# An eight-core transformer layer with one list of jobs per engine, low-rank q, k and v, and casting transfers

## The edit

Each engine has a list of its own (PE_ORDER, ACT_ORDER, DVE_ORDER, POOL_ORDER). The embedding's weight and bias are centred and turned once, and multiplied with wq, wk and wv into g of 76 rows; q, k and v are then products of g and the gathered embedding rows, scaled by their own rstd. The row variance is the quadratic form of these rows with the gram matrix of the centred embedding. The first 128 columns of wq and wk are loaded ahead of the rest. The scores are fp32 products over the 32 partitions of a head against k with the other half zeroed, and no q or k goes through device memory; the maxima of a pair are one reduction. POOL takes 1/sum. The product with v takes its operands in the other order and leaves its result transposed, so the head norm is a column scaling there. The high parts of w13 and w2 are loaded a second time from device memory by casting DMAs that POOL issues, and POOL subtracts them in pieces of one row block.

```diff
-WARM_UPS = [9, 10, 3]
-KEEP_UPS = 4
-BUSY_PAIRS = (0, 7, 8, 10, 13, 14, 15)
...
+WARM_UPS = 34
+G_COLS = [[(0, 128), (128, 256), (256, 512)], [(0, 128), (128, 256), (256, 512)], [(0, 256), (256, 512)]]
...
+PARTS = [(0, 4), (4, 8), (8, KF)]
+NORMS = [(0, 0, 2), (0, 2, 2), (1, 0, 2), (1, 2, 1), (1, 3, 1)]
...
+PE_ORDER = [('WU', 0), ('ET', 0), ('GM', 0), ('VT', 0), ('GW', (0, 0, 0)), ('QF', 0), ('GW', (0, 0, 1)), ('GW', (1, 0, 0)), ('GW', (1, 0, 1)), ('GW', (0, 1, 0)), ('GW', (0, 1, 1)), ('GW', (1, 1, 0)), ('GW', (1, 1, 1)), ('EM', 0), ('EM', 1), ('VS', 0), ('GW', (0, 2, 0)), ('GW', (0, 2, 1)), ('GW', (1, 2, 0)), ('QK', 0), ('QK', 1) ...
+POOL_ORDER = [('LN', 0), ('HI', 0), ('RS', 0), ('HI', 1), ('HI', 2), ('RS', 1), ('QE', 2), ('RS', 2), ('RS', 3), ('QE', 3), ('LO', (0, 0)), ('RS', 4), ('LO', (0, 1)), ('RS', 5), ('HI', 3), ('HI', 4), ('LO', (0, 2)), ('RS', 6), ('LO', (0, 3)), ('LO', (1, 0)), ('RS', 7), ('LO', (1, 1)), ('RS', 8), ('MS', 0), ('LO', (1, 2)), ('LO', (1, 3)), ('LO', (2, 0)), ('LO', (2, 1)), ('RS', 9), ('RS', 10), ('HI', 5), ('MS', 1), (' ...
+FILL = {('SQ', 1): 2, ('DT', 2): 1, ('QK', 3): 3, ('S', 13): 1, ('S', 9): 2, ('DT', 14): 3, ('WO', (1, 0)): 1, ('DT', 3): 1, ('SQ', 3): 1, ('SQ', 0): 1, ('SQ', 2): 2, ('S', 14): 1, ('DT', 8): 1, ('U3', (1, 2, 0)): 1, ('S', 12): 1}
...
+            load_part(0, wq_t, 0)
+            load_part(1, wk_t, 0)
...
-            for n, src in enumerate((wq_t, wk_t, wv_t)):
-                sp.dma_start(wqkv[:, n, :, :], src.rearrange("(k p) e -> p k e", p=P)).then_inc(w_in[n], 16)
...
-            def load_q(i, c):
...
-            def load_k(c):
...
-            def store_parts(c):
-
-                sp.wait_ge(qk_lo_ok, 2 * (c + 1))
-                sp.dma_start(scratch[c], qk_parts[:, c % 2, :, :].bitcast(F32)).then_inc(qk_stored[c], 16)
...
+            for part in (1, 2):
+                load_part(0, wq_t, part)
+                load_part(1, wk_t, part)
...
+            for n in range(2 * NC):
+                sp.dma_start(w13_piece(w13, n), w13_piece(w13_t.rearrange("(k p) f -> p k f", p=P), n)).then_inc(w13_in[n], 16)
...
+                elif kind == "RS":
+                    pool.wait_ge(exp_ok, 4 * (n + 1))
+                    us = slice(2 * n, 2 * n + 2)
+                    pool.tensor_tensor(ratio[:, us], sums[:, us, 1], minus_one[:, :], ALU.pow).then_inc(rs_ok, 1)
+                elif kind == "LO":
+                    m, k = n
+                    pool.wait_ge(w13_in[m], 16)
+                    pool.wait_ge(hi_in[m], 16)
+                    raw, high, low = (w13_piece(w, m)[:, k, :] for w in (w13, w13_hi, w13_lo))
+                    pool.tensor_tensor(low, raw, high.bitcast(F32), ALU.subtract).then_inc(lo_ok, 1)
...
+                elif kind == "HI":
+                    pool.wait_ge(w_in[2][1], 16)
+                    pool.dma_start(w13_piece(w13_hi, n), w13_piece(w13_t.rearrange("(k p) f -> p k f", p=P), n)).then_inc(hi_in[n], 16)
...
+                    pool.dma_start(w2_hi(k0, k1), w2_t.rearrange("(k p) d -> p k d", p=P)[:, k0:k1, :]).then_inc(hi2_in[n], 16)
...
+                elif kind == "US":
+                    i, c0, chunks = NORMS[n]
+                    act.wait_ge(av_done, NCH * i + c0 + chunks)
+                    need(act, ssq_done, 0 if i == 0 else 1 if n == 2 else 2)
+                    activation(u_sq[:, c0 * P:(c0 + chunks) * P], bank[AV_BANKS[n]][:, c0 % 2 * P:(c0 % 2 + chunks) * P], ACT.Square).then_inc(u_sq_ok, 1)
...
-                elif kind == "FS" and n % 2 == 0:
-                    act.wait_ge(w13_in[n // 2], 16)
-                    activation(w13_part(w13_hi, n), w13_part(w13_raw, n), ACT.Copy).then_inc(w13_hi_ok[0], 1)
...
+                if kind == "EC":
+                    dve.wait_ge(emb_w_in, 32)
+                    step(vec.bn_stats(stats_e[:, :], emb_w[:, :]))
+                    step(vec.bn_aggr(mv_e[:, :], stats_e[:, :]))
+                    vec.tensor_scalar(emb_c[:, :], emb_w[:, :], mv_e[:, 0:1], None, ALU.subtract).then_inc(emb_c_ok, 1)
...
+                    step(vec.tensor_tensor(prod[:, :, :], bank[FIXED_BANKS["QF", 0]][:, 0:TT * E1].rearrange("p (i e) -> p i e", i=TT), vecs[:, :, :], ALU.mult))
+                    step(vec.tensor_reduce(var_eps[:, :], prod[:, :, :], AX.X, ALU.add))
+                    vec.tensor_scalar(var_eps[:, :], var_eps[:, :], 0.0, EPS, ALU.max, ALU.add).then_inc(var_ok, 1)
...
+                        vec.tensor_scalar(vs[:, i, :], vecs[:, i, :], rstd[:, i:i + 1], None, ALU.mult).then_inc(vs_ok, 1)
...
+                            vec.tensor_scalar(k_split[:, n, a, :], b[1][:, 0:T], half_mask[:, a:a + 1], None, ALU.mult).then_inc(k_split_ok, 1)
...
                 elif kind == "MAX":
                     dve.wait_ge(scored, n + 1)
-                    vec.tensor_reduce(neg_max[:, n, :], b[0][:, :].rearrange("p (a t) -> p a t", a=2), AX.X, ALU.max,
-                                      negate=True).then_inc(max_ok, 1)
...
+                    vec.tensor_reduce(neg_max[:, 2 * n:2 * n + 2, :].rearrange("p u a -> p (u a)"), scores[n % 2][:, :].rearrange("p (a t) -> p a t", a=4),
+                                      AX.X, ALU.max, negate=True).then_inc(max_ok, 1)
...
-                    o = attn[:, heads, :]
-                    dve.wait_ge(rms_ok, 2 * i + half + 1)
-                    vec.tensor_tensor(o, o, rms[:, i, heads].unsqueeze(2).to_broadcast([P, HH, VD]), ALU.mult).then_inc(attn_ok, 1)
...
+                    vec.scalar_tensor_tensor(out=ms[:, i, heads], in0=b[0][:, T:T + chunks * HC], scalar=1.0 / VD, in1=ms[:, i, heads],
+                                             op0=ALU.mult, op1=ALU.add).then_inc(ms_ok, 1)
...
+                    vec.tensor_tensor(a_t[:, c0:c0 + chunks, :].rearrange("p k t -> p (k t)"), bank[AV_BANKS[n]][:, c0 % 2 * P:(c0 % 2 + chunks) * P],
+                                      rms_wide[:, 0:chunks * P], ALU.mult).then_inc(a_t_ok, 1)
...
+                for _ in range(FILL.get((kind, n), 0)):
+                    matmul(b[0][:, :], wq_high[:, 0:P], wq_high, start=True, stop=True)
...
+                elif kind == "GM":
+                    pe.wait_ge(emb_ct_ok, 1)
                     for k in range(KD):
-                        last = transpose(b[0][:, k * P:(k + 1) * P], x[:, n, k * P:(k + 1) * P], ident[:, :])
-                    last.then_inc(x_turned, 1)
...
+                        last = matmul(b[0][:, i * E1:(i + 1) * E1], vec_t[:, i, :], gram[:, :], start=True, stop=True)
...
+                        last = matmul(b[0][0:E1, 0:c1 - c0], emb_ct[:, k, :], wqkv[:, m, k, c0:c1], start=(k == 0), stop=(k == KD - 1))
...
-                        for k in range(KD):
-                            last = matmul(b[a][:, 0:T], wqkv[:, a, k, n * P:(n + 1) * P], x_t[:, k, :],
-                                          start=(k == 0), stop=(k == KD - 1))
...
+                    matmul(b[1][:, 0:T], g[:, 1, n * P:(n + 1) * P], vs_all, start=True, stop=True).then_inc(k_done, 1)
+                    matmul(b[0][:, 0:T], g[:, 0, n * P:(n + 1) * P], vs_all, start=True, stop=True).then_inc(q_done, 1)
...
-                    matmul(b[0][:, :], q_stack[0:SR, hd, :], k_stack[0:SR, hd, :], start=True, stop=True).then_inc(scored, 1)
+                    i, m = divmod(n, HH)
...
+                    for s in range(2):
+                        rows = slice((2 * m + s) % HC * VD, ((2 * m + s) % HC + 1) * VD)
+                        last = matmul(b[s][:, :], q_all[rows, c, i * P:(i + 1) * P], k_split[rows, c, :, :].rearrange("p a t -> p (a t)"),
+                                      start=True, stop=True)
...
-                    for _ in range(KEEP_UPS if n not in BUSY_PAIRS else 0):
-
-                        matmul(b[0][:, NORM_W:2 * NORM_W], w13_hi[:, 0, 0:P], w13_hi[:, 0, 0:NORM_W], start=True, stop=True)
...
+                    for j in range(TT):
+                        for r in range(HC):
+                            hd, rows = HC * c + r, slice(r * VD, (r + 1) * VD)
+                            last = matmul(b[0][rows, c % 2 * P:(c % 2 + 1) * P], v[:, j, hd * VD:(hd + 1) * VD], d_t[:, (2 * n + r // 2) % 4, r % 2, j, :],
                                           start=(j == 0), stop=(j == TT - 1))
...
+                            last = matmul(b[0][r * VD:(r + 1) * VD, k * P:(k + 1) * P], rms[:, i, hd:hd + 1].to_broadcast([P, VD]), ident[:, :],
+                                          start=True, stop=True)
```

More of the change, by code:

```diff
@@ L16 @@
 T, D, E = 256, 512, 75
+E1 = E + 1
 H, HD = 16, 16
@@ L88, in schedule @@
-        if 3 <= t:
-            jobs += [("AV", t - 3)]
-        jobs += end.get(t, [])
-    jobs += [("AC", (1, 0)), ("N1", (1, 1)), ("NS", (1, 1)), ("QT", 0), ("WO", (1, 0)), ("WO", (1, 1)), ("U1", (0, 0)), ("N2", (1, 1)), ("F2", 1),
[8 rows of a table removed]
+            jobs += [("DT", t - 1)]
+        if t >= 3 and t % 2 == 1:
+            jobs += [("AV", t // 2 - 1)]
+        jobs += end.get(t, [])
```

(152 more changed lines are left out.)

626 lines of the change are left out of this document (283 added, 343 removed), and 30 rows, old and new, of tables (FIXED_BANKS, end, jobs, mixed).

## The program it belongs to

```python
h = (emb[x] @ W + b) * sqrt(512)              # x: 8 x 256 tokens, emb rows of 75 numbers, h rows of 512
n = layernorm(h)
q, k, v = n @ Wq.T, n @ Wk.T, n @ Wv.T        # 16 heads; q and k split in two halves of 16, v has 32
p1, p2 = softmax(q1 @ k1.T / 4), softmax(q2 @ k2.T / 4)
attn = p1 @ v - lambda_full * (p2 @ v)
attn = rmsnorm(attn, over the 32 of a head) * subln_weight * (1 - LAMBDA_INIT)
h = h + attn @ Wo.T
xq = quant(layernorm(h))                      # rounded to steps of max|row| / 127
x1, x3 = split(xq @ w13.T)                    # 2 x 1408 columns
h = h + quant(rmsnorm(relu(x1)**2 * x3) * norm_w) @ w2.T
```

## The kernel as it stood

| | us |
|---|---|
| time, median of 3 runs | 168.77 (168.61 to 170.73) |
| the profiled execution, slowest core, span | 168.7 |
| spans of all cores | 163.9 to 168.7 |
| busy: PE, DVE, ACT, POOL | 133.6, 114.8, 76.5, 61.5 |
| mean granted TensorE clock, slowest core | 0.818 of full |
| moved by DMA | 19.73 MB, mean 117 GB/s |

### Its profile

One profiled execution on the slowest core, in us unless ns is written; L12 is line 12 of the kernel. 1 busy time (PEld: TensorE's weight loads), 2 busy tenths in 40 slices (PEclk: granted clock), 3 DMA queues, 4 the chain that ended last, 5 costly groups with the idle time before them and its releaser, 6 DMA issues.

```text
span 168.7 us, 1931 instructions; the slowest of 8 cores (163.9 to 168.7 us)
## 1 busy us (share of the span) xinstructions
PE 133.6 (79%) x592; PEld 101.5 (60%) x592; DVE 114.8 (68%) x209; ACT 76.5 (45%) x213; POOL 61.5 (36%) x43
## 2 busy tenths in 40 slices
PE   6697899208399999796699997909959969959892
PEld 6475688105045588574566966907526858848680
DVE  4971122299852999999984999995635956997301
ACT  3022112310353999694393957604051455582500
POOL 4311000399300000579256430581921976431000
PEclk9959999975957999965555898555678999996999
DMA  2189979399766999899920000000000000000011
GB/s 37 27 232 205 340 227 354 153 199 269 172 147 135 252 310 293 196 273 231 393 92 0 6 0 0 0 0 0 0 0 4 0 0 2 0 0 0 0 66 62
DMA packets 13878, 19.73 MB, mean 117 GB/s; under 512 B 2064, under 2 KB 7312, under 8 KB 13868
## 3 DMA queue, kind: packets, MB, share of 16 engines
q1 hardware_dynamic: 13708, 19.33, 40.9%
q0 software_dynamic: 160, 0.27, 0.8%
HBM read 16.98 MB, written 2.62 MB: 116 GB/s over the span
## 4 chain that ended last, share of the span: by engine, by line
DVE 34%; PE 33%; DMA 15%; ACT 5%; issue 5%; POOL 5%; SPq 0%; DVEq 0%; ACTq 0%
DMA wqkv<-wk_t 7%; DMA qk_parts<-qk_parts_sb 6%; DVE probs L564 6%; DVE neg_max L548 5%; DVE neg_lam L544 5%; DVE attn L586 5%; PE bank L712 5%; PE bank L756 4%; PE bank L741 4%; PE bank L790 4%; DVE ratio L557 3%; PE bank L791 3%; POOL rms L364 2%; PE bank L722 2%; PE bank L728 2%
## 5 line engine op out<-in xcount | busy, mean ns | idle before, releaser
L439 ACT ACTIVATE probs<-bank,neg_max 128x256 f32<-128x256 f32 x64 | 29.6, 480 | 23.5 <-DVE neg_max L548 23.2
L384 POOL TENSOR_TENSOR w_lo<-w_raw,w_hi 128x1024 fp32r<-128x1024 f32 (+1 forms) x12 | 26.0, 2185 | 31.6 <-ACT w_hi L498 31.6
L722 PE MATMUL bank<-k_stack,q_stack 96*128 96x512 f32 x32 | 17.8, 622 | 11.8 <-DMA k_stack<-qk_parts 7.8
L548 DVE TENSOR_REDUCE neg_max<-bank 128x2 f32<-128x512 f32 x32 | 21.5, 681 | 8.1 <-PE bank L722 8.1
L741 PEld LDWEIGHTS bank<-v,d_t 128*128 128x128 f32 x128 | 20.9, 246 | 0.2 <-issue 0.2
L741 PE MATMUL bank<-v,d_t 128*128 128x32 f32 x128 | 20.5, 311 | 0.0
L774 PE MATMUL bank<-w_lo,q_t 128*128 128x512 f32 (+1 forms) x48 | 19.9, 414 | 0.0
L775 PE MATMUL bank<-w_hi,q_t 128*128 128x512 f32 (+1 forms) x48 | 18.3, 381 | 0.0
L722 PEld LDWEIGHTS bank<-k_stack,q_stack 96*128 96x128 f32 x32 | 7.1, 237 | 18.6 <-issue 10.4
L564 DVE SCALAR_TENSOR_TENSOR probs<-probs,ratio 128x256 f32<-128x256 f32 x32 | 17.6, 592 | 0.6
L728 PE MATMUL bank<-ident,probs 128*128 128x128 f32 x64 | 13.0, 336 | 5.0 <-DVE probs L564 3.9
(11 more groups left out here) (122 smaller groups left out, 222.0 us busy)
## 6 DMA issues: line engine op xcount, KB each, us to landing
w_raw<-w_t SPq DMA_DIRECT2D x4, 1024.0 KB, 11.0
w_raw<-w_t SPq DMA_DIRECT2D x5, 768.0 KB, 13.3
qk_parts<-qk_parts_sb SPq DMA_DIRECT2D x4, 512.0 KB, 6.3
k_stack<-qk_parts SPq DMA_DIRECT2D x24, 64.0 KB, 2.8
q_stack<-qk_parts SPq DMA_DIRECT2D x21, 64.0 KB, 4.1
wqkv<-wq_t SPq DMA_DIRECT2D x1, 1024.0 KB, 7.6
wqkv<-wk_t SPq DMA_DIRECT2D x1, 1024.0 KB, 11.0
wqkv<-wv_t SPq DMA_DIRECT2D x1, 1024.0 KB, 13.5
```

The costliest lines, as they stand in the source:

```text
L384: pool.tensor_tensor(w13_part(w13_lo, n), w13_part(w13_raw, n), w13_part(w13_hi, n).bitcast(F32), ALU.subtract).then_inc(w13_lo_ok, 1)
L439: activation(probs[:, n % SLOTS, a, :], b[0][:, a * T:(a + 1) * T], ACT.Exp, bias=neg_max[:, n, a:a + 1], accum_out=sums[:, n, a:a + 1]).t ...
L548: vec.tensor_reduce(neg_max[:, n, :], b[0][:, :].rearrange("p (a t) -> p a t", a=2), AX.X, ALU.max, negate=True).then_inc(max_ok, 1)
L722: matmul(b[0][:, :], q_stack[0:SR, hd, :], k_stack[0:SR, hd, :], start=True, stop=True).then_inc(scored, 1)
```

## Measured

The kernel now needs 12.2% less time.

The changed kernel took 149.33 us (median of 4 runs), the kernel before 169.12 us beside it: a ratio of 0.878, with a 95% interval of 0.870 to 0.886. It is faster by about 20 us. One of its four runs took 158.0 us, with a lower granted clock on the cores of one die (0.774 to 0.835 against 0.850 to 0.883 on the other), and the ratio leaves this slower state out. The forecast was 139 us, with a range of 130 to 151 us.

The account below looks back on a forecast made before the run. The prediction took transfers to bound the start and ACT to pace the changed attention, with mostly unchanged feed-forward products behind it. 168.8 - 22 (start) - 10 (attention) + 2 (new waits) = 139 us, with 8 chances in 10 between 130 and 151 us.

Parts of the forecast that it names:

- The start was forecast at 22 us: Up to the first maxima: without the trip through device memory they come at 22 us instead of 44.1, 22 us less.
- The attention was to shrink from 71.7 to 62 us: From the first maxima to 115.8 us: ACT sets the pace as DVE loses casts and norm multiplies, 10 us less.
- Its price for ACT: In the attention: 4 x (0.480 + 0.212) + 0.61 = 3.4 us for each pair, 54 us for 16 pairs.
- Nothing was to come off behind the attention: Behind 115.8 us: the 53 us, mostly unchanged feed-forward products, stay as they are.
- 2 us were added for new waits: Over the whole kernel: new waits on the casting transfers add 2 us.
- The slower case: Attention and feed-forward: late low parts and POOL's issue work give 174 us; slower by over 2% had chance 0.03.

## Looking back

### Why the prediction was right in its range and wrong on the attention

The main cause of the measured gain is the earlier start of the attention: the first maxima moved from 44.1 to 25.5 us, and nearly all of this reached the end. With a trip through device memory put back in the changed kernel for a quarter of q and k alone, the first maxima came at 44.2 us and the time was 170.1 us, a ratio to the kernel before of 1.003: the whole gain of 20 us was gone.

Point by point:

- *The start was forecast at 22 us, 22 us earlier than before.* The mechanism was right, the size nearly: it came at 25.5 us, 18.6 us earlier. All of wk landed at 19.6 us instead of the assumed 18.3, and products, copies and scores took 5.8 us instead of 4, an estimate that was taken from no row. The operation that stood for 9.1 us in the kernel before, called one-element, works on one column (128x1).
- *The attention was to shrink from 71.7 to 62 us, paced by ACT.* This is the step that failed. It took 74.9 us, 3.6 us more than before (71.3), and PE set the pace, on a clock of 0.5 from 50 to 83 us: the scores of a pair took 2.01 us there instead of 1.06. DVE stood 17.8 us waiting for scores. The prediction noted that the scores would be plain fp32, but priced PE neither at full nor at half rate. Its price for ACT was wrong too: it added 0.480 us for an exponential and 0.212 for its sum, four times for a pair, and with a copy came to 54 us for all pairs. But the two overlap, and the exponentials follow one another every 0.45 us, so the same sum gives some 39 us (an estimate: 64 x 0.45 + 9.8 for the copies); with all its other work ACT was busy for 43.0 us of the attention.
- *What the attention missed, in numbers.* With POOL's 24 subtractions for w13 left out, two cores that kept their clock needed 54.8 us for the attention and 126.8 us in all; a core that lost it needed 67.4 us and 139.7 us. So the lost clock is worth some 13 us there. The slowest core of the changed kernel, which lost its clock and has the subtractions, needed 7.5 us more than that. That 54.8 us look like the prediction's 54 us for ACT is chance: PE was busy for 48.1 of them and ACT for 43.0.
- *Nothing was to come off behind the attention, and 2 us were added for new waits.* This stretch shrank by 6.9 us, from 53.3 to 46.4. From the last product with v to the first product with w13 on the chain the traces show 12.9 us before and 7.6 us after. In the kernel before, a multiplication of the head norm stood for 3.67 us beside a subtraction of POOL; the changed one scales the turned result in 0.29 us. This saving was there to be read from the chain before and was left at zero.

```profile
119.92 3.46 POOL L389 TENSOR_TENSOR w_lo<-w_raw,w_hi 128x1536 fp32r<-128x1536 f32 x1
119.98 3.67 DVE L586 TENSOR_TENSOR attn<-attn,rms 128x256 f32<-128x256 f32 x1 [1.53 <-POOL rms L364]
...
128.29 0.23 PE bank L774
```

```profile
105.12 0.29 DVE L544 TENSOR_TENSOR a_t<-bank,rms_wide 128x128 f32<-128x128 f32 x1 [1.79 <-ACT rms_wide L427]
...
108.00 0.23 PE scores L778
```

- *That 149.3 us lies in the range of 130 to 151 us is in part luck.* Against the forecast of 139 us the start was 3.5 us late and the attention 12.9 us long, while the rest was 8.6 us shorter than its 55 us: together the 7.8 us by which the span of 146.8 us lies above 139.
- *The slower case, low parts that come late because the queue carries 8.65 MB more, did not happen.* The first product with w13 followed the attention's output product on the chain without a wait for a low part, and DVE waited 0.6 us in all for POOL's 1/sum. With the casts back on ACT and DVE the kernel took 152.3 us, 3 us more.

That the trip alone is not the whole cause was also seen. The kernel before without it, and with fp32 scores over 32 partitions, started its attention 8.6 us earlier and still took 175.2 us against 169.9. There PE has the full q, k and v projections as well, 14.1 and 10.1 us busy, and 19.5 us of products with v, and the attention grew to 84.6 us. In the changed kernel g, q, k and v together keep PE busy for 18.6 us (9.6 + 2.1 for g, 2.0 for v, 4.9 for q and k), and the products with v for 6.5 us. That this is what makes room for the dearer scores (23.6 us, where one fp32r product each took 17.8) is argued from these busy times; neither was put back alone.

What stays open is how the 18.6 us divide between the missing trip, the narrow products and the later rounding. In the kernel before, the trip taken out moved the first maxima from 44.1 to 35.5 us, and the first rounding of w13 moved behind the first pairs moved them on to 31.7 us; the changed kernel has them at 25.5 us. That is one order of steps, and its lists differ in more than these. Open is also what made single cores lose their clock with POOL's subtractions gone.

### What to carry to other kernels

Before adding up the instructions of an engine, look at their starts: two that overlap must not be added. Before forecasting that a faster engine shortens a stage, price the busiest of the other engines in that stage at both levels of TensorE's clock; a stage that fits at 2.4 GHz may be PE's at 1.2 GHz. An earlier start reaches the end only if the stage behind it does not grow, so put the delay back in the final kernel rather than take it out of the old one to learn what it is worth. Keep POOL's SBUF work in pieces and away from DVE operations with two SBUF inputs that PE waits for.

### What the runs showed of the hardware

- PE's granted clock fell from 1.0 (2.4 GHz) to 0.5 (1.2 GHz) after a stretch of 2 us in which it was busy for 0.04 us, and stayed at 0.5 for some 33 us although PE was busy for 9.1 of 10 us in the stretch that followed. On core 2 of the same execution it fell at about 50 us too, but was back at 1.0 from 60 us on, and that core finished 7.1 us earlier (139.7 against 146.8 us).
- With half the instructions for the scores (fp32r, one pass) PE had its clock halved on the slowest core from about 33 us on instead of 50 us, and the mean granted clocks of the eight cores were 0.811 to 0.864 instead of 0.860 to 0.939. PE had less to do and a lower clock; why is not shown.
- An exponential of 128x256 on ACT took 0.48 us and the read of its sum 0.21 us, but they started every 0.45 us: the next one runs under the read.
- The products with v (128 in all) kept PE busy for 20.5 us with 32 columns moving through 128x128 weights, and for 6.5 us with 128 columns moving through 32-column weights that lie side by side for four heads.
- Four instructions for two fp32 score products (32 partitions, 512 columns each) took 1.06 us on the chain at clock 1.0, where the four of two fp32 products of 128 partitions and 512 columns took 1.94 us. The Trainium skill, "TensorEngine Tiling (Array Packing)", in its overview, says that products with a small contraction can run side by side in separate parts of the array; the traces agree, with nearly a factor of two for two heads.
- A DVE operation on one column (128x1), with both inputs in SBUF, stood for 9.14 us while POOL subtracted four pieces of 128x1024 on end; two 128x256 mixings of 0.48 us each stood for 3.58 us under pieces of 128x512.
- A 128 KB store took 10.1 us and its load back 7.7 us while about 300 GB/s of other transfers were under way.
